# Last three layers on the raw residual: weights and context centred by TensorE, the layernorm's power multiplied behind the products

## Chip, cores and metric

The program runs on the 8 cores of one Trainium2 chip. Each core takes 4 of the 32 sequences (128 tokens by 128 features, float32) and no core talks to another. The metric is device time in microseconds of the slowest core. Within a core, TensorE (PE) multiplies matrices, VectorE (DVE), ScalarE (ACT) and GpSimd (POOL) do the elementwise work, and SyncE (SP) issues the transfers. The engines meet at semaphores.

## What is computed

Eight layers follow one another, each of the form x = x + f(layernorm(x)). The change concerns the last three and the end of the one before:

```
def _layernorm(x, axis=-1, eps=1e-05):
    m = jnp.mean(x, axis=axis, keepdims=True)
    v = jnp.var(x, axis=axis, keepdims=True)
    return (x - m) / jnp.sqrt(v + eps)
...
x = x + _L2_xattn_ref(_layernorm(x), ctx_1024, ...)   # slot attention, 3 iterations
x = x + _L2_ffn_ref(_layernorm(x), gate_w, gate_b, expert_w, expert_b)
x = x + _L3_xattn_ref(_layernorm(x), ctx_1024, ctx_1024, mask)
x = x + _L3_ffn_ref(_layernorm(x), W_r, W_k, W_v, mu_r, mu_k)
```

L2_ffn has 8 experts of 128 by 128 with a bias, all computed for every token; logits x @ gate_w.T + gate_b choose 2 of the 8, and the softmax over these two weighs their outputs. L3_xattn is attention over 77 context rows, with no projection: scores x @ ctx.T / sqrt(128), mask, softmax, times ctx. L3_ffn mixes each token with the one before it by mu_k and mu_r, and gives sigmoid(xr @ W_r) times (relu(xk @ W_k) squared) @ W_v.

## The kernel before

The four sequences of a core are two pairs, g = 0 and 1. The order on each engine is the order in which the classes' methods `tensor`, `scalar`, `vector` and `gpsimd` are called, phase by phase; nothing is scheduled by a planner. The residual `chip.x` lies with tokens on the partitions. Between two layers a pair goes through this chain: the update is added to x (L303, or L2582 in the context attention); `statistics` (L244, L249, DVE) gives mean and variance; `power` (L255, L260, POOL) gives rstd = (variance + eps) ** -0.5; `normalise` (L268, DVE) writes xn = (x - mean) * rstd; `turn` (L277, PE) transposes xn, by products with an identity; ACT copies the result from PSUM to `xnT`, with features on the partitions; and the layer's first products read it. In `MixFFN` the copy goes to `padded`, which has a column of zeros ahead of each sequence for the token before.

`keep_clock` (L230) gives PE products of zeros that nobody reads: 10 in the end of the slot attention, 14 ahead of `GatedFFN`, 18 and 3 ahead of `ContextAttention` and 12 in it, 26 and 3 ahead of `MixFFN`, and some more in twos.

- `SlotAttention` (loop over 3 iterations and both pairs) ends with `turn_out` (L1893) of each pair and the additions L2148 and L303. Its POOL part ends with the powers for the next layer and with `MixFFN.prepare` (L2745 to L2754): one `memset` and five multiplications of the last layer's weights by mu and 1 - mu.
- `GatedFFN`: `route` (L2257) gives the gate's logits of a pair; `products` (L2269) nine pieces of expert outputs (9 pieces of 256 or 512 columns); DVE makes the gates (L2357 to L2379, one instruction waiting for the other, each over all four sequences); then ACT scales experts 4 to 7 of each sequence (L2323), DVE adds experts 0 to 3 to x (L2387), POOL halves ACT's results for sequences 0 to 2 (L2423, L2427), and PE adds the rest up by identity products (`add_up`, L2290, and L2311).
- `ContextAttention`: scores (L2486), mask by `copy_predicated` (L2549), minimum (L2554), exponentials (L2525), weights (L2568), transposes (L2494), sums (L2501).
- `MixFFN`: `key` (L2649 this token, L2651 the token before), `receptance` (L2658, L2660), `value` (L2667), and DVE's L2724 and L2732; SP then stores x.

`SlotsContext.aside_gpsimd` (L1741 to L1757), POOL's preparation for the slot attention, runs much earlier, beside the tree layer and the second head attention.

## Time and profile before

| | us |
|---|---|
| median of 3 runs (range) | 202.82 (202.52 to 203.0) |
| the profiled execution, its own time | 202.51 |
| its span on the slowest core (all cores) | 200.7 (200.4 to 200.7) |
| PE busy | 183.5 (91%) |
| DVE busy | 138.0 (69%) |
| ACT busy | 107.3 (53%) |
| POOL busy | 53.3 (27%) |

A span runs from the first instruction of a core to its last, so 1.8 us of the execution's time lie around it. Busy PE time includes the products of zeros. The rows that follow the diff are lines of the profile's views: in a timeline or a chain a row gives start and duration in microseconds, engine, line of the kernel, and in square brackets how long the engine had been idle and who released it.

### The profile page before, as it was taken

How to read it: one execution, taken by the hardware profiler on the slowest of the kernel's cores; microseconds unless marked ns; L12 is line 12 of the kernel's file. 1: busy time of each engine (PE TensorE's matmuls, PEld its weight loads, DVE VectorE, ACT ScalarE, POOL GpSimd, SP SyncE). 2: the span in 40 equal slices, each digit the busy share in tenths (PEclk: the TensorE clock that was granted, in tenths of full speed). 3: DMA queues.
4: the chain of work that ended last, by engine and by line, in shares of the span. 5: the costliest groups of instructions: out<-in, count | busy, mean ns of one | idle time of the engine just before them, and what ended most of it. 6: DMA issues, size and time to landing. Idle time of an engine off the chain costs nothing.

```text
span 200.7 us, 3504 instructions; the slowest of 8 cores (200.4 to 200.7 us)
## 1 busy us (share of the span) xinstructions
PE 183.5 (91%) x1132; PEld 146.6 (73%) x1132; DVE 138.0 (69%) x473; ACT 107.3 (53%) x288; POOL 53.3 (27%) x105
## 2 busy tenths in 40 slices
PE   8889998999999978999998998999989878998993
PEld 5568897878887857878875878877767665367772
DVE  2596677497678789987497985367666594966723
ACT  2566656835345854655586652747667441542241
POOL 8354361010003022654010011203103018361110
PEclk9999999999999999999999999999999999999998
DMA  5951997000000000000000000000000000000001
GB/s 94 288 179 23 319 306 235 12 0 0 0 3 0 2 2 3 0 0 2 3 0 0 2 3 0 0 0 3 0 0 2 2 3 0 0 0 0 5 0 52
DMA packets 4546, 7.74 MB, mean 39 GB/s; under 512 B 1763, under 2 KB 3555, under 8 KB 4144
## 3 DMA queue, kind: packets, MB, share of 16 engines
q1 hardware_dynamic: 4528, 7.52, 12.6%
q8 instruction: 9, 0.15, 0.3%
q14 instruction: 9, 0.07, 0.1%
HBM read 6.90 MB, written 0.26 MB: 36 GB/s over the span
## 4 chain that ended last, share of the span: by engine, by line
PE 64%; DVE 19%; ACT 5%; POOL 5%; issue 5%; POOLq 0%; DVEq 0%; ACTq 0%
PE bank L1116 7%; PE bank L1135 6%; PE bank L684 6%; PE bank L851 6%; PE bank L1493 4%; PE bank L821 3%; PE bank L1462 2%; PE bank L277 2%; PE bank L1126 2%; DVE xn L268 2%; PE bank L1856 2%; DVE head_below L706 2%; PE bank L1826 2%; DVE head_largest L711 2%; PE bank L1848 1%
## 5 line engine op out<-in xcount | busy, mean ns | idle before, releaser
L255 POOL TENSOR_TENSOR ln_shifted_var<-ln_mean_var,ln_eps 128x2 f32<-128x2 f32 x16 | 3.2, 202 | 72.1 <-DVE ln_mean_var L249 71.0
L1187 ACT ACTIVATE wide<-bank,w_tree_in 128x256 f32<-128x256 f32 (+1 forms) x32 | 13.5, 470 | 13.3 <-DVE tree_decide L1221 13.3
L951 ACT COPY head_powersT<-bank 128x384 f32<-128x384 f32 (+1 forms) x32 | 13.5, 433 | 12.5 <-PE bank L821 10.1
L684 PE MATMUL bank<-x_own_kT,head_qT 128*128 128x308 f32 x64 | 19.4, 427 | 0.9 <-DVE head_below L729 0.6
L851 PE MATMUL bank<-x_placed_v,head_powersT 128*128 128x36 f32 (+1 forms) x140 | 18.2, 269 | 0.0
L230 PE MATMUL bank<-idle 128*128 128x256 bf16 x120 | 17.3, 294 | 1.0 <-POOL rms_eps L377 1.0
L851 PEld LDWEIGHTS bank<-x_placed_v,head_powersT 128*128 128x128 f32 (+1 forms) x140 | 17.7, 191 | 0.4
L1116 PE MATMUL bank<-xnT,w_tree_in 128*128 128x256 f32 (+1 forms) x64 | 17.1, 384 | 0.0
L1135 PE MATMUL bank<-wide,w_tree_out 128*128 128x256 f32 (+1 forms) x64 | 16.5, 379 | 0.0
L230 PEld LDWEIGHTS bank<-idle 128*128 128x128 bf16 x120 | 12.6, 106 | 3.4 <-POOL rms_eps L377 1.0
L1232 DVE SCALAR_TENSOR_TENSOR wide<-bank,w_tree_in,wide 128x256 f32<-128x256 f32 (+1 forms) x32 | 14.1, 479 | 1.3 <-PE bank L1126 0.6
L821 PE MATMUL bank<-w_first,head_powers 128*128 128x128 f32 (+1 forms) x70 | 12.3, 280 | 2.0 <-issue 1.1
L684 PEld LDWEIGHTS bank<-x_own_kT,head_qT 128*128 128x128 f32 x64 | 11.1, 190 | 4.0 <-issue 1.2
L1116 PEld LDWEIGHTS bank<-xnT,w_tree_in 128*128 128x128 f32 (+1 forms) x64 | 11.4, 189 | 2.3 <-ACT wide L1187 1.0
L268 DVE TENSOR_SCALAR xn<-x_stream,ln_mean_var,ln_rstd 128x128 f32<-128x128 f32 x32 | 9.5, 341 | 4.6 <-POOL ln_rstd L260 4.6
L1135 PEld LDWEIGHTS bank<-wide,w_tree_out 128*128 128x128 f32 (+1 forms) x64 | 10.9, 190 | 1.0
L1221 DVE TENSOR_SCALAR tree_decide<-bank,w_tree_in 128x256 bf16<-128x256 f32 x16 | 7.7, 479 | 5.8 <-PE bank L1116 5.8
L821 PEld LDWEIGHTS bank<-w_first,head_powers 128*128 128x128 f32 (+1 forms) x70 | 8.4, 147 | 4.4 <-ACT head_powers L940 1.5
L260 POOL TENSOR_TENSOR ln_rstd<-ln_shifted_var,minus_half 128x2 f32<-128x2 f32 x16 | 11.2, 698 | 1.3
L940 ACT ACTIVATE head_powers<-head_below 128x616 f32<-128x616 f32 x14 | 10.1, 721 | 1.7 <-DVE head_below L722 1.0
L1462 PE MATMUL bank<-xnT,w_moe 128*128 128x256 f32 x36 | 9.9, 394 | 0.0
L725 DVE TENSOR_REDUCE head_largest<-bank 128x8 f32<-128x616 f32 x8 | 6.4, 798 | 5.1 <-PE bank L684 5.1
(280 smaller groups left out, 424.4 us busy)
## 6 DMA issues: line engine op xcount, KB each, us to landing
w_moe<-in_moe SPq DMA_DIRECT2D x1, 1184.0 KB, 10.5
w_tree_in<-in_tree_in SPq DMA_DIRECT2D x1, 1029.0 KB, 9.1
w_tree_out<-in_tree_out SPq DMA_DIRECT2D x1, 1024.0 KB, 5.4
w_gated<-in_gated SPq DMA_DIRECT2D x1, 776.0 KB, 12.2
w_slots<-in_slots SPq DMA_DIRECT2D x1, 580.0 KB, 6.9
w_masks<-in_masks SPq DMA_DIRECT2D x1, 335.8 KB, 9.5
w_x<-in_x SPq DMA_DIRECT2D x1, 323.5 KB, 5.6
x_stream<-in_x SPq DMA_DIRECT2D x2, 128.0 KB, 3.6
```

The costliest lines, as they stand in the source:

```text
L230: self.nc.tensor.matmul(self.bank[:, bank, cols(0)], self.idle[:, :], self.idle[:, 0:1].broadcast_to([128, PAIR * TOK]), start=True, stop= ...
L260: self.nc.gpsimd.tensor_tensor(out=self.rstd[:, seqs(g)], in0=self.shifted[:, seqs(g)], in1=self.minus_half[:, seqs(g)], op=ALU.pow).then_ ...
L268: last = self.nc.vector.tensor_scalar(self.xn[:, j, :], self.x[:, j, :], self.mean_var[:, j, 0:1], self.rstd[:, j:j + 1], ALU.subtract, AL ...
L684: last = chip.nc.tensor.matmul(chip.bank[:, self.SCORES + quad, 0:QUAD * KEYS], buf.qT[:, quad, seq(j)], self.context.own_kT[:, j, :, :] . ...
L821: last = nc.tensor.transpose(bank[0:m, self.TURNED + g, at * TOK:(at + 1) * TOK], powers[:, 128 * c:128 * c + m], chip.ident[:, :])
L851: last = nc.tensor.matmul(bank[:, self.SUMS, to:to + self.WIDTH].rearrange("p (h d) -> p h d", d=HEAD_DIM + 1), buf.powersT[0:m, part, at ...
L951: nc.scalar.copy(buf.powersT[:, q % QUADS, 0:size], bank[:, self.TURNED + g, 0:size])\
L1116: nc.tensor.matmul(bank[0:m, self.IN + k % self.IN_BANKS, cols(0)], w_in[:, at:at + m], chip.xnT[:, cols(g)], start=True, stop=True)\
L1135: nc.tensor.matmul(bank[:, self.OUT[g], cols(0)], w_out[0:m, t, c, :], self.masked[0:m, k % self.BUFFERS, cols(g)], start=(k % self.PER == ...
L1187: nc.scalar.activation(self.act_of[0:m, k % self.BUFFERS, cols(g)], bank[0:m, self.IN + k % self.IN_BANKS, cols(0)], ACT.Silu, bias=b_in[0 ...
L1232: nc.vector.scalar_tensor_tensor(out=self.masked[0:m, k % self.BUFFERS, cols(g)], in0=bank[0:m, self.COUNT + c, cols(0)], scalar=target[0: ...
L1462: nc.tensor.matmul(bank[:, self.up_bank(m), cols(0)], w["w_up"][:, self.order[n], :], chip.xnT[:, cols(g)], start=True, stop=True).then_in ...
```

## The change

In the last three layers the mean is no longer taken off x. A product of layernorm(x) with a matrix W is rstd * (x @ (C W)) with the centring matrix C = I - 1/128, so C is multiplied into the weights, once. `centring` is made by POOL (one `tensor_scalar` at the end of `aside_gpsimd`). PE multiplies it with the expert weights, in five chunks (three in the slot iterations, of 128, 128 and 256 columns, then two of 256), the gate weights (8 columns), the context (308 columns) and the last layer's mixed weights (512 columns); ACT copies each result back. PE then transposes x itself (`turn_stream`), which waits for x and not for statistics. The power rstd is multiplied in later: in `GatedFFN` into the logits (now per pair) and into the gates (`gate_scaled`, from `kept_scaled`, made by POOL; the gates for the bias come from POOL as well); in `ContextAttention` into the scores in PSUM (`scale`, DVE); in `MixFFN` into the transposed x (`scale`, DVE), for which PE spreads rstd over the partitions (`spread`). `normalise` is gone from the three layers, and so are most of the products of zeros there. In `GatedFFN.tensor` four of the six `add_up` products of sequence 3 now stand ahead of the one that waits for POOL. The semaphore `spread_ready` of `MixFFN` is the slot attention's `rms_spread`.

```diff
+    def turn_stream(self, pe, p, g, bank):
+        pe.wait_ge(self.updated, nth(p - 1, g))
+        for j in range(SEQS)[seqs(g)]:
+            last = self.nc.tensor.transpose(self.bank[:, bank, seq(j % PAIR)],
+                                            self.x[:, j, :], self.ident[:, :])
...
+        chip.w["first"].wait(pool)
+        nc.gpsimd.tensor_scalar(chip.centring[:, :], chip.ident[:, :], -1.0 / DIM, None, ALU.add)\
+            .then_inc(self.consts, 1)
...
             turn_updates(it, 0)
+            pe.wait_ge(self.scores_taken, nth(it, 1))
+            self.gated.centre(pe, it, 6)
             updates(it, 1)
...
+            pe.wait_ge(chip.centred, it + 1)
             turn_updates(it, 1)
+            if it == SLOT_ITERS - 1:
+                self.gated.centre(pe, 3, 2)
...
         turn_out(0)
-        chip.keep_clock(pe, 10, 1)
+        self.gated.centre(pe, 4, 0)
+        self.gated.centre_gates(pe, 1)
+        pe.wait_ge(chip.centred, 4)
+        self.x3.centre(pe, 2)
+        chip.turn_stream(pe, self.p + 1, 0, TURN[0])
         turn_out(1)
...
             take_updates(it, 0)
+            self.gated.take_centre(act, it, 6)
...
+        self.gated.take_centre(act, 3, 2)
         new_tanh(SLOT_ITERS - 1, 1)
+        self.gated.take_centre(act, 4, 0)
+        self.gated.take_centred_gates(act, 1)
...
-    SHIFTED, STEPS = 3, 10
+    SHIFTED, KEPT, INVERTED, STEPS = 7, 11, 13, 14
...
+    CHUNKS = [(0, 128), (128, 256), (256, 512), (512, 768), (768, 1024)]
...
+    def centre(self, pe, at, bank):
+        first, last = self.CHUNKS[at]
+        self.chip.nc.tensor.matmul(self.chip.bank[:, bank, 0:last - first],
+                                   self.chip.centring[:, :],
+                                   self.chip.w["gated"]["w_expert"][:, first:last],
+                                   start=True, stop=True).then_inc(self.chip.centre_made, 1)
+    def take_centre(self, act, at, bank):
+        first, last = self.CHUNKS[at]
+        act.wait_ge(self.chip.centre_made, at + 1)
+        self.chip.nc.scalar.copy(self.chip.w["gated"]["w_expert"][:, first:last],
+                                 self.chip.bank[:, bank, 0:last - first])\
+            .then_inc(self.chip.centred, 1)
...
-        chip.keep_clock(pe, 14, 1)
-        chip.turn(pe, self.p, 0, TURN[0])
-        w.wait(pe)
+        pe.wait_ge(chip.centred, self.CENTRED)
         route(0)
-        chip.turn(pe, self.p, 1, TURN[1])
+        chip.turn_stream(pe, self.p, 1, TURN[1])
         products(0)
         route(1)
-        for at in range(1, 4):
-            products(at)
+        products(1)
+        products(2)
+        pe.wait_ge(chip.centred, self.CENTRED + 1)
+        products(3)
         turn_gates()
...
+        for a in range(self.HALF):
+            add_up(3, a)
         pe.wait_ge(self.halved, 3 * PAIR + 3)
         nc.tensor.matmul(self.sum_of(2), chip.ident[:, :], self.mixed[:, 2, 0, :], start=False,
                          stop=False)
-        for a in range(self.HALF + 2):
-            add_up(3, a, a == self.HALF + 1)
+        add_up(3, self.HALF)
+        add_up(3, self.HALF + 1, True)
...
+            chip.take_turned(act, self.p, g, TURN[g])
+            if g == 0:
+                self.x3.take_centre(act, 2)
...
+            dve.wait_ge(self.routed, nth(0, g))
+            dve.wait_ge(chip.rstd_ready, nth(self.p, g))
+            for a, j in enumerate(range(SEQS)[seqs(g)]):
+                last = nc.vector.scalar_tensor_tensor(
+                    out=self.logit[:, j, :], in0=bank[:, TURN[g], a * E:(a + 1) * E],
+                    scalar=chip.rstd[:, j:j + 1], in1=w["b_gate"], op0=ALU.mult, op1=ALU.add)
+            step(last)
+            for j in range(SEQS)[seqs(g)]:
+                last = nc.vector.max(out=self.top[:, j, :], in_=self.logit[:, j, :])
+            step(last)
+            step(nc.vector.tensor_tensor(out=self.shifted[:, seqs(g), :],
+                                         in0=self.logit[:, seqs(g), :],
+                                         in1=bc(self.top[:, seqs(g), 0], 2, E),
+                                         op=ALU.subtract), False)
+            for j in range(SEQS)[seqs(g)]:
+                last = nc.vector.max_index(self.top_at[:, j, :], self.top[:, j, :],
+                                           self.logit[:, j, :])
+            step(last, g == 1)
...
+        assert step.count == self.KEPT
         step(nc.vector.tensor_reduce(total, kept, AX.X, ALU.add))
         step(nc.vector.reciprocal(total, total))
-        step(nc.vector.tensor_tensor(out=self.gate[:, :, :], in0=kept, in1=bc(total, 2, E),
-                                     op=ALU.mult))
+        assert step.count == self.INVERTED
+        dve.wait_ge(self.by_pool, 1)
+        step(nc.vector.tensor_tensor(out=self.gate_scaled[:, :, :], in0=self.kept_scaled[:, :, :],
+                                     in1=bc(total, 2, E), op=ALU.mult))
...
+        pool.wait_ge(self.step_done, self.KEPT)
+        self.chip.nc.gpsimd.tensor_tensor(
+            out=self.kept_scaled[:, :, :], in0=self.kept[:, :, :],
+            in1=bc(self.chip.rstd[:, :], 2, GATED), op=ALU.mult).then_inc(self.by_pool, 1)
+        pool.wait_ge(self.step_done, self.INVERTED)
+        self.chip.nc.gpsimd.tensor_tensor(
+            out=self.gate[:, :, :], in0=self.kept[:, :, :], in1=bc(self.total[:, :], 2, GATED),
+            op=ALU.mult).then_inc(self.by_pool, 1)
...
-                                        chip.xnT[:, seq(j)], chip.ctxT[:, j, 0:KEYS],
+                                        chip.xnT[:, seq(j)], self.centred_ctxT[:, j, :],
...
-        chip.keep_clock(pe, 18, 5)
-        chip.turn(pe, self.p, 0, TURN[0])
-        chip.keep_clock(pe, 3, 4)
-        chip.turn(pe, self.p, 1, TURN[1])
+        chip.turn_stream(pe, self.p, 0, self.TURNED[0])
+        chip.turn_stream(pe, self.p, 1, self.TURNED[1])
         scores(0)
+        chip.keep_clock(pe, 2, TURN[0])
         scores(1)
-        chip.keep_clock(pe, 12, TURN[0])
+        chip.keep_clock(pe, 20, TURN[0])
...
+        def scale(g):
+            dve.wait_ge(self.scores_ready, nth(0, g))
+            dve.wait_ge(chip.rstd_ready, nth(self.p, g))
+            nc.vector.tensor_tensor(out=self.negated(g), in0=self.negated(g),
+                                    in1=bc(chip.rstd[:, seqs(g)], 2, KEYS),
+                                    op=ALU.mult).then_inc(self.scaled_replaced, 1)
...
-        for g in PAIRS:
-            chip.normalise(dve, self.p, g)
         dve.wait_ge(self.masks_ready, 1)
         for g in PAIRS:
+            scale(g)
             replace(g)
             least(g)
...
+        def centre():
+            pe.wait_ge(self.prepared, 3)
+            nc.tensor.matmul(bank[:, self.WEIGHTS, :], chip.centring[:, :],
+                             self.weights[:, :, :].rearrange("p i d -> p (i d)"),
+                             start=True, stop=True).then_inc(chip.centre_made, 1)
...
+        def spread(g):
+            pe.wait_ge(chip.rstd_ready, nth(self.p, g))
+            for a, j in enumerate(range(SEQS)[seqs(g)]):
+                last = nc.tensor.matmul(bank[:, self.R + g, seq(a)],
+                                        chip.rstd[:, j:j + 1].broadcast_to([128, 128]),
+                                        chip.ident[:, :], start=True, stop=True)
+            last.then_inc(self.spread_ready, 1)
...
-        chip.keep_clock(pe, chip.BETWEEN, 3)
-        chip.turn(pe, self.p, 0, TURN[0])
-        w.wait(pe)
-        pe.wait_ge(self.prepared, 3)
+        centre()
+        chip.turn_stream(pe, self.p, 0, self.TURNED[0])
         chip.keep_clock(pe, 3, 3)
-        chip.turn(pe, self.p, 1, TURN[1])
-        key(0)
-        key(1)
+        chip.turn_stream(pe, self.p, 1, self.TURNED[1])
+        pe.wait_ge(chip.centred, GatedFFN.CENTRED + 2)
+        spread(0)
+        chip.keep_clock(pe, 3, 3)
+        key_now(0)
+        spread(1)
+        key_before(0)
+        key_now(1)
+        key_before(1)
...
-        take_turned(0)
-        take_turned(1)
+        take_centre()
+        for g in PAIRS:
+            chip.take_turned(act, self.p, g, self.TURNED[g])
...
+        def scale(g):
+            dve.wait_ge(self.spread_ready, nth(SLOT_ITERS, g))
+            dve.wait_ge(chip.xnT_ready, nth(self.p - 1, g))
+            nc.vector.tensor_tensor(out=self.padded[:, seqs(g), 1:],
+                                    in0=by_seq(chip.xnT[:, cols(g)]),
+                                    in1=by_seq(bank[:, self.R + g, cols(0)]),
+                                    op=ALU.mult).then_inc(self.padded_ready, 1)
```

PE between the slot attention and the gated layer, before, from `turn_out` of pair 0 (L1893) to the transposes of pair 1 (L277):

```order
L1893 MATMUL bank<-w_first,slots_h 128x128 [waits slots_h_ready]
L1893 MATMUL bank<-w_first,slots_h 128x128
L230 MATMUL bank<-idle 128x256 x10
L1893 MATMUL bank<-w_first,slots_h 128x128 [waits slots_h_ready]
L1893 MATMUL bank<-w_first,slots_h 128x128
L230 MATMUL bank<-idle 128x256 x14
L277 MATMUL bank<-w_first,xn 128x128 [waits xn_ready]
L277 MATMUL bank<-w_first,xn 128x128
L2257 MATMUL bank<-w_gated,xnT 128x8 [waits xnT_ready,w_gated_loaded]
L2257 MATMUL bank<-w_gated,xnT 128x8
L277 MATMUL bank<-w_first,xn 128x128 [waits xn_ready]
L277 MATMUL bank<-w_first,xn 128x128
```

The same place with the change (L2267, L2281 and L2559 are centring products, L287 transposes x, L2321 is `route`):

```order
L1909 MATMUL bank<-w_first,slots_h 128x128 [waits slots_h_ready]
L1909 MATMUL bank<-w_first,slots_h 128x128
L2267 MATMUL bank<-w_gated,centring 128x256
L2281 MATMUL bank<-w_gated,centring 128x8
L2559 MATMUL bank<-ctxT,centring 128x308 [waits centred]
L287 MATMUL bank<-w_first,x_stream 128x128 [waits updated]
L287 MATMUL bank<-w_first,x_stream 128x128
L1909 MATMUL bank<-w_first,slots_h 128x128 [waits slots_h_ready]
L1909 MATMUL bank<-w_first,slots_h 128x128
L2321 MATMUL bank<-w_gated,xnT 128x8 [waits xnT_ready,centred]
L2321 MATMUL bank<-w_gated,xnT 128x8
L287 MATMUL bank<-w_first,x_stream 128x128 [waits updated]
```

The 24 products of zeros have gone, three centring products and the transposes of x for pair 0 now stand ahead of `turn_out` of pair 1.

POOL between the slot attention and the halving additions, before:

```order
L2745 MEMSET wide 128x4
L2747 TENSOR_SCALAR mix_one_less_mu<-w_mix 128x2 [waits w_mix_loaded]
L2754 TENSOR_SCALAR wide<-w_mix 128x128 [waits mix_prepared]
L2754 TENSOR_SCALAR wide<-w_mix,mix_one_less_mu 128x128
L2754 TENSOR_SCALAR wide<-w_mix 128x128
L2754 TENSOR_SCALAR wide<-w_mix,mix_one_less_mu 128x128
L2423 TENSOR_TENSOR wide<-wide 128x128 [waits gated_by_scalar] x2
L2427 TENSOR_TENSOR wide<-wide 128x128 [waits gated_halved]
```

The same place with the change:

```order
L2881 MEMSET wide 128x4
L2883 TENSOR_SCALAR mix_one_less_mu<-w_mix 128x2 [waits w_mix_loaded]
L2890 TENSOR_SCALAR wide<-w_mix 128x128 [waits mix_prepared]
L2890 TENSOR_SCALAR wide<-w_mix,mix_one_less_mu 128x128
L2890 TENSOR_SCALAR wide<-w_mix 128x128
L2890 TENSOR_SCALAR wide<-w_mix,mix_one_less_mu 128x128
L2496 TENSOR_TENSOR gated_kept_scaled<-gated_kept,ln_rstd 128x32 [waits gated_step_done]
L2500 TENSOR_TENSOR gated_gate<-gated_kept,gated_total 128x32 [waits gated_step_done]
L2506 TENSOR_TENSOR wide<-wide 128x128 [waits gated_by_scalar] x2
```

Two instructions on which the gates depend now stand behind the weights' preparation, whose place has not changed.

PE at the start of the last layer, before, behind the sums of the context attention:

```order
L230 MATMUL bank<-idle 128x256 x26
L277 MATMUL bank<-w_first,xn 128x128 [waits xn_ready]
L277 MATMUL bank<-w_first,xn 128x128
L230 MATMUL bank<-idle 128x256 [waits mix_prepared,w_mix_loaded]
L230 MATMUL bank<-idle 128x256 x2
L277 MATMUL bank<-w_first,xn 128x128 [waits xn_ready]
L277 MATMUL bank<-w_first,xn 128x128
L2649 MATMUL bank<-wide 128x256 [waits mix_padded_ready]
L2651 MATMUL bank<-wide 128x256
L2649 MATMUL bank<-wide 128x256 [waits mix_padded_ready]
L2651 MATMUL bank<-wide 128x256
```

The same place with the change (L2761 spreads rstd, L2768 is `key_now`):

```order
L2753 MATMUL bank<-wide,centring 128x512 [waits mix_prepared]
L287 MATMUL bank<-w_first,x_stream 128x128 [waits updated]
L287 MATMUL bank<-w_first,x_stream 128x128
L232 MATMUL bank<-idle 128x256 x3
L287 MATMUL bank<-w_first,x_stream 128x128 [waits updated]
L287 MATMUL bank<-w_first,x_stream 128x128
L2761 MATMUL bank<-w_first,ln_rstd 128x128 [waits rstd_ready,centred]
L2761 MATMUL bank<-w_first,ln_rstd 128x128
L232 MATMUL bank<-idle 128x256 x3
L2768 MATMUL bank<-wide 128x256 [waits mix_padded_ready]
L2761 MATMUL bank<-w_first,ln_rstd 128x128 [waits rstd_ready]
L2761 MATMUL bank<-w_first,ln_rstd 128x128
```

The centring product of 512 columns takes the place of 26 products of zeros, and the spread of each pair's rstd stands ahead of that pair's key products.

## Rows read from the trace of the kernel before

**Rows 1.** The page: the shares of the chain that ended last, by engine.

```profile
PE 64%; DVE 19%; ACT 5%; POOL 5%; issue 5%; POOLq 0%; DVEq 0%; ACTq 0%
```

**Rows 2.** Timeline, 163 to 176 us, core 0: the gates of `GatedFFN` come about.

```profile
164.81 0.44 PE L1893 MATMUL bank<-w_first,slots_h 128*128 128x128 f32 x2 [0.68 <-DVE slots_h L2109]
...
167.00 0.69 POOL L260 TENSOR_TENSOR ln_rstd<-ln_shifted_var,minus_half 128x2 f32<-128x2 f32 x1
...
167.73 0.60 DVE L268 TENSOR_SCALAR xn<-x_stream,ln_mean_var,ln_rstd 128x128 f32<-128x128 f32 x2 [0.60 <-POOL ln_rstd L260]
...
169.89 0.60 POOL L2754 TENSOR_SCALAR wide<-w_mix,mix_one_less_mu 128x128 f32<-128x128 f32 x1
...
170.34 0.19 DVE L2357 TENSOR_TENSOR gated_logit<-bank,w_gated 128x32 f32<-128x32 f32 x1 [2.01 <-PE bank L2257]
...
170.98 0.19 DVE L2362 TENSOR_TENSOR gated_shifted<-gated_logit,gated_top 128x32 f32<-128x32 f32 x1
...
171.76 0.23 DVE L2369 TENSOR_TENSOR gated_match<-gated_top_at,w_moe 128x64 f32<-128x64 uint32 x1
...
173.16 1.14 ACT L2323 ACTIVATE wide<-bank,gated_gate 128x128 f32<-128x128 f32 x4 [1.73 <-DVE gated_gate L2379]
```

**Rows 3.** Timeline, 88.1 to 89.6 us: DVE beside POOL.

```profile
88.17 1.22 POOL L740 TENSOR_TENSOR head_below<-head_below,head_largest 128x616 f32<-128x616 f32 x1 [1.18 <-DVE head_largest L711]
...
88.31 1.22 DVE L1008 TENSOR_TENSOR head_out<-head_raw,head_inverse 128x128 f32<-128x128 f32 x1
```

**Rows 4.** Lines alone: duration in ns, minimum/median/maximum, first and last start.

```profile
L1008 DVE TENSOR_TENSOR head_out<-head_raw,head_inverse x6: 291/293/1224, 20.4 to 96.5; 128x128 f32<-128x128 f32 x6
...
L2397 DVE TENSOR_TENSOR x_stream<-x_stream,wide x1: 561/561/561, 176.9 to 176.9; 128x256 f32<-128x256 f32 x1
...
L2423 POOL TENSOR_TENSOR wide<-wide x6: 449/455/636, 173.9 to 177.1; 128x128 f32<-128x128 f32 x6
```

**Rows 5.** Timeline, 176 to 181.9 us: the end of the gated layer on PE and ACT.

```profile
178.32 0.49 PE L2311 MATMUL bank<-wide,w_first 128*128 128x128 f32 x2 [0.16 <-POOL wide L2427]
178.35 0.64 ACT L2345 ACTIVATE wide<-bank,gated_gate 128x128 f32<-128x128 f32 x2
...
178.64 1.50 PE L2290 MATMUL bank<-wide,w_first 128*128 128x128 f32 x12
```

**Rows 6.** The chain that ended last, 180.2 to 187.9 us: start, us, what.

```profile
180.25 0.42 DVE x_stream L303
...
181.85 0.71 POOL ln_rstd L260
...
184.58 0.33 DVE x_smallest L2554
...
187.36 0.54 PE bank L2501 x4
```

**Rows 7.** The same chain, 187 to 198.4 us.

```profile
190.80 0.21 POOL ln_shifted_var L255
...
191.81 0.61 DVE xn L268 x2
...
192.91 0.43 PE bank L2649 x2
...
194.64 0.22 PE bank L2658 x2
```

**Rows 8.** Timeline, 71 to 76 us: POOL's preparation beside the second head attention.

```profile
71.86 1.00 POOL L1756 TENSOR_TENSOR slots_ctx_rms<-slots_ctx_energy,minus_half 77x4 f32<-77x4 f32 x1
...
72.92 0.87 DVE L716 TENSOR_TENSOR head_below<-head_below,head_largest 128x308 f32<-128x308 f32 x2
```

**Rows 9.** Timeline, 157 to 163 us: PE in the last slot iteration.

```profile
158.34 0.71 PE L1865 MATMUL bank<-slots_v,slots_powers 78*128 78x129 f32 x4 [0.59 <-DVE slots_powers L2062]
...
161.02 0.70 PE L1879 MATMUL bank<-slots_update,w_slots 128*128 128x256 f32 x2 [0.46 <-ACT slots_update L1979]
```

**Rows 10.** Windows, core 0: PE, PEld, DVE, ACT, POOL busy, granted clock, DMA share, GB/s.

```profile
198.00:200.70 2.70, 0.00 (x0) 0.00 (x0) 0.31 (x1) 0.00 (x0) 0.00 (x0) 0.76 0.32 93
```

138 lines of the change are left out of this document (79 added, 59 removed).

## The prediction

> **What bounds the kernel now.** I read the page first: the chain that ended last runs through PE for 64% of the span and through DVE for 19% [rows 1]. That is an average over eight layers, so I then read the timeline and the chain from 162 us to the end, the only stretch that the change rewrites, and one place far ahead of it where POOL gets a new instruction. In this stretch PE's busy time is no bound: between layers PE multiplies zeros, while the path goes over DVE and POOL. In the gated layer the power of pair 1 is done at 167.69, normalising runs from 167.73 for 0.60, and the logits come at 170.34: 2.65 us behind the power, for normalising, transposing, copying and an expert product of 512 columns that stands ahead of `route`; 2.82 us later, at 173.16, the first scaling starts [rows 2]. In the context attention the power ends at 182.56 and the minimum of pair 0 begins at 184.58 [rows 6]. In the last layer the power is done by 191.8, normalising takes 0.61, and the key products start at 192.91 [rows 7]. The change takes normalise, transpose and copy out of these three chains.
>
> **The gated layer.** The transposes now wait for x alone, so the logits of pair 1 can follow the power at 167.73. The logits of pair 0, their largest and their indices are made while POOL works out that power. Of the 2.82 us, the logits take 0.23, the four MAX8 0.41, the shift 0.19, the four index searches 0.59, and from the match at 171.76 on 1.40 [rows 2]. Half of MAX8 and of the searches goes to pair 0: 0.23 + 0.21 + 0.19 + 0.30 + 1.40 = 2.33, so the gates would be ready at 170.06 instead of 173.16, a gain of **3.1 us if nothing else stood in the way**.
>
> Two things do. First, POOL's queue: `kept_scaled`, which the gates now need, stands behind `MixFFN.prepare`, whose last multiplication ends at 170.49 [rows 2]. An addition of 128x2 takes POOL 0.21 [rows 7] and one of 128x128 0.45 [rows 4], so 128x32 some 0.26; with DVE's last 0.19 and the hand-overs the gates come at 171.05, a gain of 2.1. Second, DVE now makes its gates beside POOL's four multiplications. At 88.31 DVE's L1008, both inputs in SBUF, took 1.22 us and ended at 89.53, just behind POOL's L740 (88.17 for 1.22) [rows 3]; its median is 0.29 [rows 4]. So a DVE instruction with two SBUF inputs waits for the end of POOL's running one. Shift, match and kept are such instructions, and `gate_scaled` too, which meets POOL's own product for the bias gates. That DVE gets in between two of POOL's is seen at L2397, 0.56 long, and L2423, 0.64 against 0.45 [rows 4]. I take one wait each at the ends of the first, second and third multiplication (about 168.6, 169.4, 170.1), each of which puts POOL back by 0.1: POOL ends at 170.8, `kept_scaled` at 171.05, the bias gates at 171.3, `gate_scaled` at 171.45. Gain **1.7 us**. If DVE got in only behind the fourth, shift, search, match and kept (1.0 together) would follow 170.49, then `kept_scaled` and two more steps: 172.4, a gain of 0.8. Ends: 0.8 and 3.1.
>
> The Trainium skill bears on which instructions wait (SBUF — State Buffer, section "Who interferes with whom"): a DVE instruction with two SBUF inputs contends with a GpSimd instruction that reads SBUF, one with at most one such input does not, and whoever comes first holds the shared ports for its whole instruction. Rows 3 agree for two inputs. By this rule the new logits (one input in PSUM) and the scalings of the context attention and the last layer are free; if only long instructions met this, the gated layer would give 2.1.
>
> Behind the gates the layer is as before: PE works through nine products or more, so a shift of the gates is a shift of all. At its end PE idles 0.16 ahead of 178.32 for POOL, then does seven identity products till 180.14 [rows 5]. With four of them moved ahead of the wait they follow the expert products without a gap, and ACT's last two inputs (from 178.35, 0.64 together) are there in time [rows 5]: gain **0.25** (0.1 to 0.35).
>
> **The context attention.** From the addition at 180.25 the power of pair 1 is done at 182.56, unchanged. Now x is transposed from 180.71 (0.44), copied beside it, scores(0) end near 181.6; scale, replace and minimum take 0.36 each (the minimum's 0.33 and a hand-over) and end for pair 0 at 182.68. Those of pair 1 follow at once, its power being there, and end at 183.75 instead of 185.55 (the minimum of pair 0 began at 184.58, took 0.33, and the steps of pair 1 took as long again) [rows 6]. Behind it nothing changes up to the sums at 187.36. Gain **1.8** (1.3 to 2.1). It is no more since scaling is a new step on DVE, which now runs without a gap, and is what is late next. The 20 products of zeros behind scores(1) end when weights(0) do.
>
> **The last layer.** The 512-column centring product (twice 0.43) and its copy lie beside the two additions and the statistics. Behind the power stood from 191.81 on 0.61 for normalising, 0.44 for transposing and four key products of 0.43 till 194.64 [rows 7]. Now spread(1) (0.44) starts at 192.0, when key_now(0) is through, and three key products follow, with scale(1) beside the first: 192.0 + 0.44 + 3 x 0.43 = 193.75. Gain **0.85** (0.4 to 1.1).
>
> **What is added elsewhere.** The five chunks: a chunk of 256 columns takes 0.43, and PE idles 0.59 ahead of the updates and 0.46 ahead of the gates of pair 1 [rows 9], where they stand; ACT's copies fall into its own gaps. At the end, centring (0.43, 0.2, 0.52) and transposing pair 0 (0.44) must fit between `turn_out(0)` and 164.81, when h of pair 1 is ready [rows 2]: they end near 164.7. Zero, if the clock stays; without these covers up to 0.3 per iteration. POOL's product for `centring`, 0.60 as for 128x128 before [rows 2], starts at 72.86, when DVE begins its two L716 with two SBUF inputs, on the path there [rows 8]: by rows 3 one of them waits. Cost between 0 (absorbed in the head attention) and 0.6; I take **+0.5**, since DVE goes on without a pause behind it.
>
> **Sum.** -1.7 - 0.25 - 1.8 - 0.85 + 0.5 = -4.1 us, 202.51 to 198.4 for the profiled execution. The median before is 0.3 above that execution, which would give 198.7; I forecast **198.6**.
>
> **The rivals.**
> 1. *No waits at the ports:* gates at 171.05, no cost at 72.9: -2.1 - 0.25 - 1.8 - 0.85 = -5.0, 197.6. For it: small instructions may slip through; against it rows 3. 22%.
> 2. *Every bound of the ports the wrong way:* -0.8 - 0.25 - 1.8 - 0.85 + 0.6 = -3.1, 199.5. For it: POOL's four multiplications had no gap between them; against it L2397. 20%.
> 3. *The slot iterations are held up:* ACT's copy or the wait for `centred` is late, 0.3 in each of three iterations: +0.9 on my sum, 199.4. Against it the gaps of rows 9. 7%.
> 4. *The clock falls, slower than before:* 58 products of zeros go, and real ones must keep the clock at 2.4 GHz. In the last 2.7 us, with no TensorE work, the granted clock was 0.76 on average [rows 10], so it does fall when PE stops. Should it go to 1.2 GHz behind the gated layer, where PE now waits most, the products on the path double: about 2.2 us in the context attention and 4.8 in the last layer, +7.0 - 4.1 = +2.9, 205.5. It decides from 4.1 us of path products at half clock on. Against it: no stretch that I can work out in the new order leaves PE idle for more than 1.0 us. 5%. The Trainium skill (TensorE: Matmul & The Clock Gate, Part 4) says that transposes do not count as busy time for the clock; transposes now stand where zeros were. No run here shows it; it is in these 5%.
> 5. *The change doesn't take the chain out,* since `route` or scores wait for something else (centred weights): ACT's copies of them end near 165.6, two us early. 1%.
>
> My forecast keeps 45%. The range holds the forecast, rivals 1 to 3 and most of the bounds, and leaves out the clock and the case in which all bounds end well: **197.0 to 200.6**. About 0.2% is what a measurement of this kernel can tell from no change. Faster by more: 0.93; within: 0.01; slower: 0.06.
>
> **What would show it.** In the new profile: the first scaling near 171.45 (gated layer, if nothing ahead moves; 0.5 later in absolute time); POOL's four multiplications back to back with `kept_scaled` behind them, and DVE's shift, match and kept longer than 0.2; L716 or its like at 72.9 longer than 0.48; addition at the end of the gated layer 6.85 behind the first scaling; minimum of pair 1 ending 3.5 behind the start of that addition; the key products before the power of pair 1. I am wrong if `kept_scaled` is not what the gates wait for, if PE's granted clock is under 1.00 anywhere before 190, or if the slot iterations grow.

## The result

The changed kernel takes 198.22 us in the median of 4 runs (197.87 to 198.32), the kernel before, run beside it, 202.67 (202.5 to 203.0): ratio 0.9776, 95% interval 0.9764 to 0.9788. The forecast was 198.6.

The profiled execution took 198.12 us against 202.51. First the spans of the cores, with the granted clock:

```profile
core 0: 195.8 us, clock 1.000
core 3: 196.3 us, clock 1.000
core 7: 196.3 us, clock 1.000
```

Cores 3 and 7 stand out by 0.5 us. On core 3 the first head layer waits for a transfer of weights, ahead of anything that the change touches; this is the row of PE on core 0 and on core 3:

```profile
7.70 1.11 PE L502 MATMUL bank<-w_rest,ctxT 128*96 128x128 f32 x8
...
8.42 1.11 PE L502 MATMUL bank<-w_rest,ctxT 128*96 128x128 f32 x8 [0.59 <-DMA w_rest<-in_rest]
```

0.72 us later in the row, 0.47 later from there on; core 7 shows the same wait (0.44, the product at 8.40). So core 0 is compared with core 0 below: 200.7 before, 195.8 after, a gain of 4.9 us in the span where the slowest cores show 4.4.

**Where it went, by stage.** Each number is a difference of two starts or ends in the timeline of core 0. The stages run from the end of POOL's L1766 (L1756 before), the last instruction ahead of the new `centring`, to the last start of `slots_h` (L2139), to the end of POOL's second power behind it, to the first scaling (L2389), to the addition L313 that ends the gated layer, to the first L2686 (the context attention's update), to the end of SP's issue of the last store (L2743, at 193.58 for 0.39).

| stage | before | after | gain | forecast |
|---|---|---|---|---|
| rest of the program up to the last `slots_h` | 91.47 | 91.52 | -0.05 | -0.5 |
| to the power of pair 1 | 3.36 | 3.28 | 0.08 | 0 |
| to the first scaling | 5.47 | 3.22 | 2.25 | 1.7 |
| to the end of the gated layer | 7.09 | 6.57 | 0.52 | 0.25 |
| context attention | 7.75 | 5.80 | 1.95 | 1.8 |
| last layer | 10.72 | 10.73 | -0.01 | 0.85 |
| sum | 125.86 | 121.12 | 4.74 | 4.1 |

The first stage starts at 72.86 and 72.85. Another 0.15 of the 4.9 lies behind that issue (1.98 and 1.83 to the end of the span); I have no cause for it. Core 4 gives the same stages within 0.02 in both kernels.

The gated layer on core 0 of the changed kernel (columns as in the timelines ahead: start, us, engine, line, what):

```profile
166.96 0.69 POOL L262 TENSOR_TENSOR ln_rstd<-ln_shifted_var,minus_half 128x2 f32<-128x2 f32 x1
...
167.75 0.36 DVE L2424 SCALAR_TENSOR_TENSOR gated_logit<-bank,ln_rstd,w_gated 128x8 f32<-128x8 f32 x2
...
168.15 0.24 DVE L2429 MAX8 gated_top<-gated_logit 128x8 f32<-128x8 f32 x2
...
168.42 0.17 DVE L2431 TENSOR_TENSOR gated_shifted<-gated_logit,gated_top 128x16 f32<-128x16 f32 x1
...
168.57 0.61 POOL L2890 TENSOR_SCALAR wide<-w_mix,mix_one_less_mu 128x128 f32<-128x128 f32 x1
...
168.91 0.22 DVE L2440 TENSOR_TENSOR gated_match<-gated_top_at,w_moe 128x64 f32<-128x64 uint32 x1
...
169.42 0.19 DVE L2446 TENSOR_TENSOR gated_kept<-gated_is_kept,gated_power 128x32 f32<-128x32 f32 x1
...
169.73 0.60 POOL L2890 TENSOR_SCALAR wide<-w_mix,mix_one_less_mu 128x128 f32<-128x128 f32 x1
169.87 0.18 DVE L2450 RECIPROCAL gated_total<-gated_total 128x4 f32<-128x4 f32 x1
170.30 0.24 POOL L2496 TENSOR_TENSOR gated_kept_scaled<-gated_kept,ln_rstd 128x32 f32<-128x32 f32 x1
170.50 0.24 POOL L2500 TENSOR_TENSOR gated_gate<-gated_kept,gated_total 128x32 f32<-128x32 f32 x1
170.64 0.19 DVE L2453 TENSOR_TENSOR gated_gate_scaled<-gated_kept_scaled,gated_total 128x32 f32<-128x32 f32 x1 [0.59 <-POOL gated_kept_scaled L2496]
170.79 0.28 PE L2339 MATMUL bank<-w_first,gated_gate 128*32 128x128 f32 x1 [0.62 <-POOL gated_gate L2500]
170.87 0.88 ACT L2389 ACTIVATE wide<-bank,gated_gate_scaled 128x128 f32<-128x128 f32 x3 [2.01 <-DVE gated_gate_scaled L2453]
```

What answers to the logits at 170.34 and the scaling at 173.16 [rows 2] is L2424, the logits of pair 1, at 167.75 and the scaling at 170.87. DVE has `kept` at 169.42 and the inverse at 169.87, and then stands idle for 0.59 us until POOL, which does the weights' four multiplications first, has made `kept_scaled`. That queue is as forecast. The waits at the ports are not there: DVE's shift, match and kept, each with two SBUF inputs and each beside a multiplication of POOL, take 0.17, 0.22 and 0.19; in e10 below, where no multiplication stands beside them, they take the same.

The end of the gated layer, the context attention and the last layer:

```profile
177.44 0.42 DVE L313 TENSOR_TENSOR x_stream<-bank,x_stream 128x256 f32<-128x256 f32 x1 [0.64 <-PE bank L2354]
...
180.55 0.32 DVE L2658 TENSOR_REDUCE x_smallest<-bank 128x2 f32<-128x154 f32 x1
...
183.24 0.61 DVE L2686 SCALAR_TENSOR_TENSOR x_stream<-bank,x_inverse,x_stream 128x128 f32<-128x128 f32 x2 [0.98 <-PE bank L2599]
...
186.32 0.69 POOL L262 TENSOR_TENSOR ln_rstd<-ln_shifted_var,minus_half 128x2 f32<-128x2 f32 x1
...
187.10 0.70 PE L2768 MATMUL bank<-wide 128*128 128x256 f32 x2 [0.24 <-DVE wide L2851]
...
187.63 0.61 PE L2761 MATMUL bank<-w_first,ln_rstd 128*128 128x128 f32 x4
...
188.28 0.42 DVE L2851 TENSOR_TENSOR wide<-xnT,bank 128x256 f32<-128x256 f32 x1 [1.24 <-PE bank L2761]
...
189.72 0.38 PE L2781 MATMUL bank<-wide 128*128 128x128 f32 x2
```

The addition is 6.57 behind the first scaling (6.85 forecast), the minimum of pair 1 ends 3.43 behind the start of the addition (3.5 forecast). In the last layer the power of pair 1 ends at 187.01, but its spread starts at 187.63, since `key_now(0)` (L2768) stands ahead of it and is itself waiting for `scale(0)`. The receptance (L2781) begins at 189.72, 2.71 us behind the power. In the kernel before the same distance is 2.70: 191.78 to 194.48 in its timeline, where the chain of waits had 194.64 [rows 7]. The new order takes just as long as the old one.

### The profile page after: what moved, and what is told of

It reads as the page before. It is cut to its first block, busy times and chain, and to the rows that moved or that the text cites. A ratio compares the mean times of both kernels' runs of the same rounds, so it can differ in the third digit from the quotient of the medians.

```text
span 196.3 us, 3451 instructions; the slowest of 8 cores (195.7 to 196.3 us)
## 1 busy us (share of the span) xinstructions
PE 181.6 (93%) x1098; PEld 144.4 (74%) x1098; DVE 136.9 (70%) x469; ACT 109.7 (56%) x296; POOL 54.2 (28%) x108
## 4 chain that ended last, share of the span: by engine, by line
PE 65%; DVE 17%; ACT 5%; issue 4%; DMA 3%; POOL 3%; SPq 1%; DVEq 0%; ACTq 0%
PE bank L1126 7%; PE bank L1145 7%; PE bank L694 6%; PE bank L861 6%; PE bank L1503 4%; PE bank L831 3%; DMA w_rest<-in_rest 3%; PE bank L1472 2%; PE bank L1136 2%; PE bank L2333 2%; PE bank L1872 2%; DVE head_below L716 2%; PE bank L1842 2%; DVE head_largest L721 2%; PE bank L1864 1%
## 5 line engine op out<-in xcount | busy, mean ns | idle before, releaser
L232 PE MATMUL bank<-idle 128*128 128x256 bf16 x62 | 10.9, 326 | 1.0 <-POOL rms_eps L387 1.0
L1503 PE MATMUL bank<-w_moe,wide 128*128 128x128 f32 x72 | 9.7, 281 | 0.0
L1503 PEld LDWEIGHTS bank<-w_moe,wide 128*128 128x128 f32 x72 | 9.0, 191 | 1.0 <-issue 0.8
```

The costliest lines, as they stand in the source:

```text
L232: self.nc.tensor.matmul(self.bank[:, bank, cols(0)], self.idle[:, :], self.idle[:, 0:1].broadcast_to([128, PAIR * TOK]), start=True, stop= ...
L1503: last = nc.tensor.matmul(bank[:, self.OUT[g], seq(a)], self.units[:, k, seq(j)], w["w_down"][:, k, :], start=(n == 0 and a == 0), stop=(n ...
```

## The experiments

Each kernel differs from the changed one in the edit shown. The times are medians of the runs; the stages say where a difference lies, since they repeat to 0.02 us where the medians scatter by 0.2. They are those of the table above, on core 0.

| kernel | median us (range) | ratio to before, 95% | slots | power | scaling | end of gated | context | last layer | sum |
|---|---|---|---|---|---|---|---|---|---|
| the changed kernel again (a0) | 198.10 (197.74 to 198.16) | 0.9762 (0.9749 to 0.9774) | 91.53 | 3.28 | 3.22 | 6.57 | 5.80 | 10.73 | 121.13 |
| e1 | 198.29 (198.13 to 198.45) | 0.9775 (0.9763 to 0.9788) | 92.16 | 3.28 | 2.67 | 6.77 | 5.80 | 10.73 | 121.41 |
| e5 | 197.63 (197.44 to 199.48) | 0.9759 (0.973 to 0.9788) | 91.54 | 3.27 | 3.22 | 6.57 | 5.81 | 10.34 | 120.75 |
| e9 | 197.81 (197.54 to 198.19) | 0.9754 (0.9741 to 0.9766) | 92.15 | 3.28 | 2.66 | 6.77 | 5.79 | 10.34 | 120.99 |
| e2 | 198.13 (198.1 to 198.33) | 0.977 (0.9757 to 0.9784) | 91.64 | 3.27 | 3.03 | 6.77 | 5.81 | 10.73 | 121.25 |
| e3 | 198.50 (198.15 to 198.61) | 0.9788 (0.9775 to 0.9802) | 91.53 | 3.28 | 3.22 | 7.09 | 5.80 | 10.73 | 121.65 |
| e4 | 197.95 (197.76 to 198.62) | 0.9764 (0.9746 to 0.9782) | 91.53 | 3.29 | 3.21 | 6.57 | 5.81 | 10.71 | 121.12 |
| e6 | 199.96 (199.83 to 200.32) | 0.9864 (0.9849 to 0.988) | 91.53 | 3.29 | 3.21 | 6.57 | 7.75 | 10.73 | 123.08 |
| e7 | 197.99 (197.69 to 198.12) | 0.9759 (0.9746 to 0.9771) | 91.54 | 3.29 | 3.22 | 6.58 | 5.77 | 10.73 | 121.13 |
| e8 | 200.79 (199.7 to 202.09) | 0.9892 (0.9862 to 0.9923) | 91.53 | 3.29 | 3.22 | 6.57 | 6.49 | 11.79 | 122.89 |
| e10 | 197.40 (197.19 to 197.45) | 0.9735 (0.9721 to 0.9748) | 91.54 | 3.28 | 2.66 | 6.77 | 5.79 | 10.35 | 120.39 |
| e11 | 197.74 (197.45 to 197.79) | 0.9749 (0.9736 to 0.9763) | 91.53 | 3.29 | 3.23 | 6.57 | 5.45 | 10.74 | 120.81 |

**a0.** The changed kernel as it is, for comparison.

> The changed kernel as it is, on the chip of the three that follow, so that they can be set against it. Both theories: ratio 0.978 to the kernel before, about 198.2 us.

**e1: is it POOL's queue that the gates wait for?**

```diff
             half_of_rest(it, 0)
+            if it == 0:
+                self.mix.prepare(pool)
...
-        self.mix.prepare(pool)
```

> The four multiplications of MixFFN.prepare (2.37 us of POOL's queue) stand in the first slot iteration instead of ahead of kept_scaled. Theory (POOL's queue is what the gates wait for, 0.59 us of DVE's idle time ahead of gate_scaled): gates, and the end, 0.4 to 0.6 earlier than the changed kernel, 197.6 to 197.8. Rival (DVE's own chain, or PE's products ahead of the gates, end there as well): under 0.15 earlier. Rival 2 (2.37 us more of POOL in the slot iterations is on a path there): the end of the slots comes later by up to 2.4 and the kernel is slower than the changed one.

The theory came true for the gates and rival 2 for the end: in the sum the kernel is 0.28 slower than the changed one. The first scaling moved up by 0.55 (3.22 to 2.67), so the queue is what the gates waited for. Of this, 0.20 was given back in the next stage: the bias gates are now made behind `gate_scaled`, and the end of the gated layer follows PE's transposition of the bias gates (L2339), not the scaling. It is 6.65 from there to the addition in the changed kernel (170.79 to 177.44), in e1 (170.98 to 177.63), e2 (171.31 to 177.96) and e10 (170.32 to 176.97). And the slot iterations grew by 0.63, POOL and DVE on core 0 of e1:

```profile
136.80 0.55 DVE L2133 TENSOR_TENSOR slots_new<-slots_new,wide 128x256 f32<-128x256 f32 x1 [0.24 <-ACT slots_new L2021]
...
137.90 0.86 POOL L2891 TENSOR_SCALAR wide<-w_mix 128x128 f32<-128x128 f32 x1
...
139.32 0.54 POOL L2197 TENSOR_SCALAR wide<-wide 128x256 f32<-128x256 f32 x1
139.83 0.71 POOL L2191 TENSOR_TENSOR slots_rms<-slots_energy,minus_half 128x2 f32<-128x2 f32 x1
139.96 0.43 DVE L2133 TENSOR_TENSOR slots_new<-slots_new,wide 128x256 f32<-128x256 f32 x1 [0.37 <-POOL wide L2197]
```

`half_of_rest(0, 1)` (L2197) started at 139.32; in a0 it stood at 138.55 behind 2.42 us of idle time, which 3.2 us of preparation do not fit into. DVE waited 0.37 for it, and the power behind it (L2191), on which PE waits in the next iteration, started at 139.83 where a0 has 139.04.

**e5: the order in the last layer.**

```diff
         spread(0)
         chip.keep_clock(pe, 3, 3)
-        key_now(0)
         spread(1)
+        key_now(0)
```

> In the last layer PE makes spread(1) ahead of key_now(0). Theory (the path runs spread(0), scale(0), key_now(0), spread(1), scale(1), key_now(1), since a spread takes 0.61 to 0.68 and not 0.44): spread(1) then lies beside scale(0), and the end comes 0.2 to 0.45 earlier than the changed kernel, 197.8 to 198.0. Rival (the power of pair 1 ends the wait, not the order): key_now(0) is only put back and the end comes within 0.1 of the changed kernel, or later.

The last layer is 0.39 shorter, as the theory had it. Core 4 of e5, where the power of pair 1 ends at 186.89:

```profile
186.94 0.71 PE L2761 MATMUL bank<-w_first,ln_rstd 128*128 128x128 f32 x4 [0.20 <-POOL ln_rstd L262]
...
187.49 0.60 PE L2768 MATMUL bank<-wide 128*128 128x256 f32 x2
187.69 0.42 DVE L2851 TENSOR_TENSOR wide<-xnT,bank 128x256 f32<-128x256 f32 x1 [0.76 <-PE bank L2761]
...
189.22 0.38 PE L2781 MATMUL bank<-wide 128*128 128x128 f32 x2
```

The spread starts 0.05 behind the power (0.62 in the changed kernel), `scale(1)` follows at 187.69, beside `key_now(0)`, and the receptance at 189.22, 2.33 behind the power and not 2.71. One of the six executions took 199.48: its core 0 alone has 197.6 us and a mean granted clock of 0.991, where the other cores have 0.997 or more. No trace shows where that core lost its clock; e9 and e10, with the same order, show none such in ten executions.

**e9: e1 and e5 together.**

> Both edits of the two kernels before it. If they are on one path one after the other, as I think, the gains add: 0.6 to 1.0 earlier than the changed kernel, 197.2 to 197.6, ratio to the kernel before 0.973 to 0.975. If either is hidden, the sum is that of the other alone.

The gains do add stage by stage (2.66, 6.77, 10.34), but so does the loss of e1 in the slots: 0.14 better than the changed kernel in the sum. The expected 0.6 to 1.0 was missed, since it left rival 2 of e1 out.

**e2: the ports.** The same five instructions of POOL with two SBUF tensors instead of a tensor and a number:

```diff
-        nc.gpsimd.tensor_scalar(chip.centring[:, :], chip.ident[:, :], -1.0 / DIM, None, ALU.add)\
+        nc.gpsimd.tensor_tensor(out=chip.centring[:, :], in0=chip.ident[:, :],
+                                in1=self.mean_col[:, 0:1].broadcast_to([128, 128]),
+                                op=ALU.subtract)\
...
-            last = nc.gpsimd.tensor_scalar(self.weights[:, at, :], w[name], factor, None, ALU.mult)
+            last = nc.gpsimd.tensor_tensor(out=self.weights[:, at, :], in0=w[name],
+                                           in1=factor.broadcast_to([128, DIM]), op=ALU.mult)
```

> POOL's instruction for centring and its four multiplications in MixFFN.prepare read two tensors in SBUF instead of one tensor and a number; the values are the same. Theory (a DVE instruction with two SBUF inputs waits for a POOL instruction only if that has two SBUF inputs as well): DVE's shift, match or kept beside the four, 0.17 to 0.22 long now, grow to 0.5 or more in at least one place, DVE's pair of L726 at 73 us grows by 0.3 or more, and the kernel is 0.4 to 1.5 slower than the changed one. Rival (the slow L1008 of the kernel before was about something else): these lengths stay, and only POOL's own instructions may be longer.

Core 0 of e2:

```profile
168.82 0.40 POOL L2892 TENSOR_TENSOR wide<-w_mix,mix_one_less_mu 128x128 f32<-128x128 f32 x1
168.94 0.32 DVE L2433 TENSOR_TENSOR gated_shifted<-gated_logit,gated_top 128x16 f32<-128x16 f32 x1
...
169.54 0.40 POOL L2892 TENSOR_TENSOR wide<-w_mix,mix_one_less_mu 128x128 f32<-128x128 f32 x1
169.57 0.45 DVE L2442 TENSOR_TENSOR gated_match<-gated_top_at,w_moe 128x64 f32<-128x64 uint32 x1
```

DVE's shift takes 0.32 instead of 0.17 (the theory had 0.5 or more in one place) and ends at 169.26, just behind POOL's end at 169.22; the match takes 0.45 instead of 0.22 and ends at 170.02, just behind POOL's 169.94. These are the waits that the prediction saw in [rows 3], where POOL's instruction had two SBUF inputs too. Kept (L2448, 0.19) comes when POOL's four are through. The pair L726 at 73 us took 1.06 (0.94 with one input, 0.87 before), less than the 0.3 more that was expected. Nor was the kernel 0.4 to 1.5 slower: POOL's four multiplications take 0.40 each with two tensors against 0.60 to 0.62 with one and a number, so POOL is through by 169.94 and waits for `kept`, and the gates come 0.19 earlier behind the power. The later bias gates take 0.20 back, and 0.11 is lost in the first stage.

**e3: PE's order at the end of the gated layer, alone.**

```diff
-        for a in range(self.HALF):
-            add_up(3, a)
         pe.wait_ge(self.halved, 3 * PAIR + 3)
         nc.tensor.matmul(self.sum_of(2), ...)
-        add_up(3, self.HALF)
-        add_up(3, self.HALF + 1, True)
+        for a in range(self.HALF + 2):
+            add_up(3, a, a == self.HALF + 1)
```

> The identity products at the end of the gated layer in the order of the kernel before. Theory (the reordering gave 0.25 to 0.5 by itself): the addition comes 0.25 to 0.5 later behind the first scaling than in the changed kernel (6.57), so 198.5 to 198.7. Rival (the gain there came from the bias gates, which now stand ahead of gate_scaled, and PE's order hardly matters): under 0.15.

Core 0 of e3:

```profile
175.91 0.49 PE L2375 MATMUL bank<-wide,w_first 128*128 128x128 f32 x2 [0.25 <-POOL wide L2508]
...
176.23 1.50 PE L2354 MATMUL bank<-wide,w_first 128*128 128x128 f32 x12
...
177.84 0.42 DVE L313 TENSOR_TENSOR x_stream<-bank,x_stream 128x256 f32<-128x256 f32 x1 [1.16 <-PE bank L2354]
```

0.52 later (7.09 against 6.57), all of the stage's gain. In e3 PE waits 0.25 for POOL at 175.91 and then has twelve products ahead of it. In a0, the changed kernel, eight follow the expert products at once, the product that waits comes at 176.38 without a wait, and four are left. ACT's last two inputs (L2411, 175.84 for 0.64) end at 176.48, before PE wants them at 176.60. The bias gates, the rival, are not the cause: they stand ahead of `gate_scaled` in e3 as well.

**e4: the last layer as before, alone** (the class `MixFFN` of the kernel before, preparation included).

> The last layer as in the kernel before (normalise, transpose, copy, key products), all else changed. My prediction's sum: 0.85 later than the changed kernel, 199.1. What the profile after suggests: the last layer takes as long either way, within 0.2, but the four multiplications are gone ahead of kept_scaled unless they stand there before as well, so the gates stay where they are: 198.1 to 198.4.

The last layer takes 10.71 against 10.73: nothing, where my sum had 0.85. This whole part of the change gives no time.

**e6: the context attention as before, alone** (normalise behind the power, then transposes, copies and scores; zeros 18, 3 and 12).

> The context attention as in the kernel before (normalise behind the power, then transpose, copy, scores), all else changed. Theory (the order gave 1.8 to 1.95): 1.8 to 2.1 later, 200.0 to 200.3. Rival (part of that gain came from the gated layer's end): 1.3 or less.

1.95 later in that stage (7.75, as in the kernel before) and 0.00 elsewhere.

**e7 and e11: what is late next in the context attention?** e7 leaves out the scaling of the scores by rstd, e11 also shortens the zeros behind the scores:

```diff
-            scale(g)
+            dve.wait_ge(chip.rstd_ready, nth(self.p, g))
             replace(g)
...
-        chip.keep_clock(pe, 20, TURN[0])
+        chip.keep_clock(pe, 14, TURN[0])
```

> Leaves out the scaling of the scores by the reciprocal deviation in the context attention (DVE's two L2646). Theory (DVE runs through scale, replace and minimum of both pairs without a gap, so each scaling is 0.3 of path): 0.5 to 0.7 earlier than the changed kernel, 197.5 to 197.7. Rival (the wait for the power of pair 1 or PE's products end there): under 0.3.

> Leaves out the scaling of the scores in the context attention, as the unscaled kernel before, and has 14 products of zeros instead of 20 behind scores(1). Theory (without the scalings the zeros are what weights(0) wait for on PE, and that hid the gain): from the addition that ends the gated layer to the first L2686 it takes 5.3 to 5.5 instead of 5.80, and the end comes 0.3 to 0.5 earlier than the changed kernel. Rival (another step, ACT's powers or the power of pair 1, ends there): within 0.15 of the unscaled kernel with 20.

e7 gave 0.03, e11 0.35. Core 0 of e7, then core 4 of e11:

```profile
180.72 0.33 DVE L2672 COPY_PREDICATED x_weight<-x_valid,x_powers 128x154 f32<-128x154 uint32 x1
...
181.54 0.26 PEld L2592 LDWEIGHTS bank<-w_first,x_weight 128*77 128x77 f32 x2
```

```profile
180.52 0.33 DVE L2672 COPY_PREDICATED x_weight<-x_valid,x_powers 128x154 f32<-128x154 uint32 x1
...
180.90 0.21 PEld L2592 LDWEIGHTS bank<-w_first,x_weight 128*77 128x77 f32 x2 [0.25 <-DVE x_weight L2672]
```

In e7 the weights of pair 0 are there at 181.05 (180.72 + 0.33), but PE loads them for the transposition at 181.54 only, when its 20 products of zeros are through. With 14 of them PE waits for DVE and starts 0.05 behind it. The theory of e7 (0.5 to 0.7) was wrong. The forecast named DVE's chain as what is late next; it is the zeros, and right ahead of them that chain: in a0 the weights are there at 181.19 and PE loads them at 181.32, 0.13 behind and not 0.05. No run has fewer zeros and the scaling in place, so what the zeros alone cost is not shown; by these two distances it is an estimated 0.08.

**e8: the clock.** The 34 products of zeros from the end of the slots on are left out (2 ahead of `turn_out(0)`, 2, 20, 2 and 2 in the context attention, 3 and 3 in the last layer).

```diff
-        chip.keep_clock(pe, 20, TURN[0])
...
-        chip.keep_clock(pe, 3, 3)
```

> All products of zeros from the gated layer on are left out. Theory of the clock (what remains of the zeros still holds it up): the granted clock falls under 0.9 behind 165 us and the kernel is 1 to 6 slower than the changed one. Rival (the real products and the transposes are enough): granted clock 1.00 up to the last layer and the time within 0.3 of the changed kernel.

Windows of core 0 (PE, PEld, DVE, ACT, POOL busy, granted clock, DMA share, GB/s), and the row of PE in the second:

```profile
171.00:177.40 6.40, 6.40 (x31) 4.18 (x30) 5.51 (x23) 4.88 (x19) 4.46 (x11) 1.00 0.00 0
180.00:183.00 3.00, 1.11 (x5) 0.88 (x6) 1.99 (x16) 1.81 (x9) 0.00 (x0) 0.84 0.01 3
183.00:185.00 2.00, 2.00 (x10) 1.88 (x9) 0.95 (x5) 0.37 (x1) 0.00 (x0) 0.50 0.00 0
185.00:187.00 2.00, 2.00 (x6) 0.89 (x4) 1.60 (x12) 0.50 (x2) 1.08 (x3) 0.50 0.00 0
187.00:189.00 2.00, 1.43 (x7) 1.00 (x5) 0.42 (x1) 0.72 (x3) 0.70 (x2) 0.53 0.00 0
189.00:191.00 2.00, 1.92 (x10) 1.44 (x11) 0.42 (x1) 0.42 (x2) 0.00 (x0) 1.00 0.00 0
```

```profile
181.45 0.44 PE L2591 MATMUL bank<-w_first,x_weight 128*77 128x128 f32 x2 [1.87 <-DVE x_weight L2667]
```

Up to 180 us nothing changes in the stages; the gated layer holds the full clock without zeros. Behind the scores PE is idle for 1.87 us, then works for 0.44 and is idle for another 0.44. In finer windows the granted clock is 1.00 up to 182.0, 0.55 from there to 182.5 and 0.50 behind that, which is 1.2 GHz. It is back at 1.00 in the window from 189, and on core 4 in that from 186. That costs 0.69 in the context attention and 1.06 in the last layer on core 0 (0.40 and 0.56 on core 4). The median is 2.7 above a0, more than these stages give: the slowest core of an execution has up to 199.0 us at a mean granted clock of 0.974, and two of the six executions, the profiled one among them, last 3.2 and 3.3 us longer than their slowest core, where the others have 1.7 to 2.0; for this I have no cause. My rival 4 had this mechanism, but not for the changed kernel: there the granted clock is 1.00 in every window from 160 to 195, with 20 of the 34 products just where PE would be idle (14 did as well in e11). The 34 went together, so which of them are needed is not shown. The Trainium skill (TensorE: Matmul & The Clock Gate, Part 4) says that a transpose does not count as busy time of TensorE in the same way; no run here separates transposes from other products, so this stays open.

**e10: a better place for the preparation, and e5.**

```diff
+            if it == 1:
+                self.mix.prepare(pool)
             half_of_rest(it, 0)
...
-        self.mix.prepare(pool)
```

> MixFFN.prepare stands in the second slot iteration, between the powers and half_of_rest(1, 0), where POOL is idle for 5.48 us in the changed kernel (142.43 to 147.90), and spread(1) stands ahead of key_now(0). Theory (in the first place tried, the 3.2 us of prepare put half_of_rest(0, 1) back by 0.77, and that alone cost the 0.66; the queue ahead of kept_scaled is worth 0.55, of which 0.2 is given back behind it): the end of the slots stays where it is, the end comes 0.35 + 0.38 = 0.7 earlier than the changed kernel, 197.3 to 197.5. Rival (prepare lengthens the slot iterations wherever it stands, by DVE or by its transfer): end of the slots 0.2 or more later, 197.7 or more.

Core 4 of e10:

```profile
142.74 0.90 POOL L2891 TENSOR_SCALAR wide<-w_mix 128x128 f32<-128x128 f32 x1
...
144.79 0.60 POOL L2891 TENSOR_SCALAR wide<-w_mix,mix_one_less_mu 128x128 f32<-128x128 f32 x1
147.91 0.40 POOL L2197 TENSOR_SCALAR wide<-wide 128x256 f32<-128x256 f32 x1 [2.52 <-ACT wide L2015]
...
169.59 0.24 POOL L2497 TENSOR_TENSOR gated_kept_scaled<-gated_kept,ln_rstd 128x32 f32<-128x32 f32 x1 [2.05 <-DVE gated_kept L2447]
```

The preparation is through at 145.39 and leaves 2.52 us idle ahead of `half_of_rest(1, 0)`, which starts where it did (147.90 in a0). The slots take 91.54, `kept_scaled` waits for DVE, and the sum is 0.74 shorter: 197.40 us, ratio 0.9735 (0.9721 to 0.9748). It is the fastest kernel of the study, 0.7 us under the changed one.

## Why the prediction came out as it did

The time was 0.4 from the forecast and inside the range, but the terms erred on both sides and cancelled in part: the last layer gave 0.86 less than its term, and the other stages 1.5 more than theirs. That the time came so close is in part luck.

- **Gated layer, 1.7: mis-sized, 2.25 measured** (2.33 with the stage ahead). What the gates wait for was right: POOL's queue, shown by e1 and e10. The step that failed is "I take one wait each at the ends of the first, second and third multiplication". I took a row with two SBUF inputs on POOL's side [rows 3] for a row about any POOL instruction. The changed kernel and e2 show the two cases. Without these waits the sum gave 2.1, which was rival 1's; of the rest, 0.16 is POOL, whose last multiplication ends at 170.33 and not at 170.49, mostly since the first takes 0.62 where it took 0.72. No run has the gated layer as it was with all else changed, so the 2.25 is read from the two timelines; e1 and e10 show what its new end waits for.
- **Reordered identity products, 0.25: mis-sized, 0.52** (e3). The prediction took the wait for POOL from PE's own row, 0.16 of idle time [rows 5]. The row of the weight loads at the same place in the kernel before has 0.56:

```profile
178.32 0.30 PEld L2311 LDWEIGHTS bank<-wide,w_first 128*128 128x128 f32 x2 [0.56 <-POOL wide L2427]
```

The gain is near this second figure, and in e3 the loads stand idle for 0.66 at that place. That the loads are the right measure is argued from these rows, not shown by a run of its own.
- **Context attention, 1.8: held, 1.95** (e6). That the new scaling on DVE is late next held only together with the zeros behind the scores (e7, e11), which the prediction had as ending at the same time.
- **Last layer, 0.85: wrong, 0.0** (e4). The step was "Now spread(1) (0.44) starts at 192.0, when key_now(0) is through, and three key products follow, with scale(1) beside the first". `key_now(0)` is not through by then: it waits for `scale(0)`, which waits for `spread(0)`, and the spreads take 0.61 to 0.68 each (four loads and products; I had priced them by the two of a transposition). So spread(1) starts 0.62 behind the power and not 0.2, and the path is spread(1), scale(1), key_now(1), key_before(1), as long as normalise, transpose, copy and keys were. e5 takes out the wait for `key_now(0)` and gains 0.39; behind its spread come all four key products (187.49 to 189.22), where the sum had three.
- **POOL's `centring`, +0.5: wrong, +0.05.** It stood beside L726 as forecast, and the pair took 0.94 instead of 0.87: the same misreading of the ports. With two tensors on POOL's side (e2) it took 1.06, still 0.3 short of the term.
- **Nothing for the slot iterations and the clock:** held; 91.52 against 91.47 in all, and the granted clock of 1.00 up to 195.

Rival 1 (no waits at the ports, -5.0) described the mechanism better than the forecast did. Measured are -4.74 by stages. Its 197.6 counts from 202.6, while the forecast counts from 202.7. Its sum holds the 0.85 of the last layer as well, which did not come, and falls short by 0.65 in the others (0.23, 0.27 and 0.15). The medians differ by 4.45, in a0's comparison by 4.68; in the profiled execution, where the difference is 4.39, the two late cores account for the rest of the 4.9. Late cores are in the other executions too, and in both kernels: in a0's comparison the slowest core has 195.9 to 196.4 us against 200.8 to 201.3, where the quickest have 195.7 and 200.4. So the medians hold the same change within some tenths.
